# The last tile's attention scores placed ahead of the gate and feed-forward of the tile before it

## The diff under test

For tile 46 (`early`), TensorE does the scores of tile 47 between the sixth half projection and tile 46's gate. ScalarE and VectorE do the first softmax steps of tile 47 ahead of tile 46's gate steps, the row sums follow the gate's first two instructions, and the lower half of `v` comes ahead of the gate steps. The gate sums of tile 46 go to `ps_t`, the banks of the transposes, as do its turned hidden sums. In step 47 (`last`) the copy of tile 46's hidden sums comes after the copy of the high half of the probabilities, and the evacuation of tile 46's feed-forward after their low half. The two PSUM tensors change places in the allocation. All other tiles keep their order.

```diff
+        ps_t = ctx.enter_context(nc.psum_tensor("ps_t", [P, D], F32))
         ps_a = ctx.enter_context(nc.psum_tensor("ps_a", [P, 2 * D], F32))
-        ps_t = ctx.enter_context(nc.psum_tensor("ps_t", [P, D], F32))
+        ps_g2 = ps_t[:, 0:NE + NL]
+        ps_hs2 = ps_t[:, HALF:HALF + NL].bitcast(F16)
...
 # VectorE
+                if not last:
+                    if not (isinstance(j, int) and j == 0):
+                        ffn_evac(j - 1, (s + 2) % 3)
+                    shifted_scores(j)
+                    row_sums(j)
...
                 v.tensor_tensor(pT2[:, 1, :], pT, pT2[:, 0, :], ALU.subtract).then_inc(S["p_lo"], 1)
+                if last:
+                    ffn_evac(j - 1, (s + 2) % 3)
...
+                if early:
+                    shifted_scores(j + 1)
+                    low_v(j + 1)
...
                 v.tensor_reduce(nmx, lg, AX.X, ALU.max, negate=True).then_inc(S["lg"], 1)
+                if early:
+                    row_sums(j + 1)
                 dve.wait_ge(S["gexp"], j + 1)
...
-                if more:
+                if more and not early:
                     low_v(j + 1)
...
 # ScalarE
+                if not last:
+                    exponential(j)
                 place_v_hi(j, (2, 3))
...
                 a.activation(pT2[:, 0, :], pT, ACT.Copy).then_inc(S["p_hi"], 1)
+                if last:
+                    copy_hidden(j - 1, ps_hs2)
                 place_v_lo(j, (1, 2, 3))
...
+                if early:
+                    exponential(j + 1)
                 act.wait_ge(S["lg"], j + 1)
...
+                if not early:
+                    copy_hidden(j, ps_hs)
...
 # TensorE
+                if not last:
+                    scores(j, 0)
...
-                pe.wait_ge(S["c_both"], 2 * j + 2)
+                if early:
+                    scores(j + 1, 1)
+                else:
+                    pe.wait_ge(S["c_both"], 2 * j + 2)
+                gate, turned = (ps_g2, ps_hs2) if early else (ps_g, ps_hs)
```

More of the change, by code:

```diff
@@ L653, in ffn_evac, with shifted_scores @@
                     v.scalar_tensor_tensor(hs, pj[k][:, :], fac[:, 5:6], hs, ALU.mult, ALU.add).then_inc(S["fev"], 1)
[L655 to L658, removed]
+            def shifted_scores(j):
                 p3 = prob.rearrange("p (t g) -> p t g", g=32)
@@ L668, in step, with row_sums @@
                 v.tensor_tensor(p3, p3, smax[:, :, None].broadcast_to([P, 32, 32]), ALU.subtract).then_inc(S["ssub"], 1)
+            def row_sums(j):
                 dve.wait_ge(S["sexp"], j + 1)
-                v.tensor_reduce(ssum[:, :], p3, AX.X, ALU.add).then_inc(S["ssum_d"], 1)
+                v.tensor_reduce(ssum[:, :], prob.rearrange("p (t g) -> p t g", g=32), AX.X, ALU.add).then_inc(S["ssum_d"], 1)
                 dve.wait_ge(S["ssum_d"], 2 * j + 1)
@@ L674, in step @@
                 v.tensor_scalar(srec[:, :], ssum[:, :], P_SCALE, None, ALU.mult).then_inc(S["srec_d"], 1)
+            def step(j, s, ready, count, more=True):
+                make = ready is not None
+                last = isinstance(j, int) and j == NTILE - 1
+                early = isinstance(j, int) and j == NTILE - 2
+                if not last:
[3 more added lines that the diff above has]
+                    row_sums(j)
                 if more:
@@ L722, in step @@
                     split_lo(j + 2, x1T, "x1_hi", "x1_lo")
+                if early:
+                    shifted_scores(j + 1)
+                    low_v(j + 1)
+                gate, hidden = (ps_g2[:, 0:NE], ps_g2[:, NE:NE + NL]) if early else (ps_g[:, 0:NE], ps_g[:, NE:NE + NL])
                 lg, e8, p8, t8 = (moe[:, 8 * k:8 * k + 8] for k in range(4))
@@ L736, in step @@
                 dve.wait_ge(S["gate_ps"], j + 1)
-                mchain(v.tensor_scalar(lg, ps_g[:, 0:NE], fac[:, 6:7], None, ALU.mult))
+                mchain(v.tensor_scalar(lg, gate, fac[:, 6:7], None, ALU.mult))
                 v.tensor_reduce(nmx, lg, AX.X, ALU.max, negate=True).then_inc(S["lg"], 1)
+                if early:
+                    row_sums(j + 1)
                 dve.wait_ge(S["gexp"], j + 1)
@@ L753, in step @@
                 mchain(v.tensor_tensor(hsf[:, :].rearrange("p (e r) -> p e r", e=NE),
-                                       ps_g[:, NE:NE + NL].rearrange("p (e r) -> p e r", e=NE),
+                                       hidden.rearrange("p (e r) -> p e r", e=NE),
                                        w0[:, :, None].broadcast_to([P, NE, RANK]), ALU.mult))
@@ L893, in angles_of, with exponential @@
                 a.activation(expv, expv, ACT.Exp).then_inc(S["t_sin"], 1)
-            def step(j, s, make, tok, more=True):
+            def exponential(j):
                 cross(j, "scores", prob, "s_cross")
@@ L899, in step, with copy_hidden @@
                 a.activation(prob, prob, ACT.Exp, scale=fac[:, 3:4]).then_inc(S["sexp"], 1)
+            def copy_hidden(j, src):
+                act.wait_ge(S["hst_ps"], j + 1)
+                a.activation(hsT[:, :], src, ACT.Copy).then_inc(S["hst_sb"], 1)
+            def step(j, s, make, tok, more=True):
+                last = isinstance(j, int) and j == NTILE - 1
+                early = isinstance(j, int) and j == NTILE - 2
+                if not last:
+                    exponential(j)
                 place_v_hi(j, (2, 3))
@@ L927, in step @@
                     angles_of(j - 1)
-                act.wait_ge(S["hst_ps"], j + 1)
-                a.activation(hsT[:, :], ps_hs, ACT.Copy).then_inc(S["hst_sb"], 1)
+                if not early:
+                    copy_hidden(j, ps_hs)
             for j in range(NTEXT - 1):
@@ L1022, in _, with scores @@
                     spread_norm(w + 1)
-            def step(j, make, tok, more=True):
-                first = isinstance(j, int) and j == 0
+            def scores(j, ahead):
                 pe.wait_ge(S["dq_hi"], G * (j + 1))
@@ L1029, in step @@
                 pe.wait_ge(S["k_lo"], j + 1)
-                if not first:
-                    pe.wait_ge(S["hs_d"], j)
-                    pe.wait_ge(S["hst_sb"], j)
+                if not (isinstance(j, int) and j == 0):
+                    pe.wait_ge(S["hs_d"], j - ahead)
+                    pe.wait_ge(S["hst_sb"], j - ahead)
                     pe.wait_ge(S["c_both"], 2 * j)
                 attend(kT2, "scores")
+            def step(j, make, tok, more=True):
+                first = isinstance(j, int) and j == 0
+                last = isinstance(j, int) and j == NTILE - 1
+                early = isinstance(j, int) and j == NTILE - 2
+                if not last:
+                    scores(j, 0)
                 if more:
@@ L1060, in step @@
                     transposes(j + 2, "xn1", "x1t_ps")
-                pe.wait_ge(S["c_both"], 2 * j + 2)
+                if early:
[3 more added lines that the diff above has]
+                gate, turned = (ps_g2, ps_hs2) if early else (ps_g, ps_hs)
                 for k in range(KC):
                     for a, (x, y) in enumerate(PASSES):
-                        ins = t.matmul(ps_g, x2T[:, x, k, :], ga_split[:, y, k, :],
+                        ins = t.matmul(gate, x2T[:, x, k, :], ga_split[:, y, k, :],
                                        start=(k == 0 and a == 0), stop=(k == KC - 1 and a == 2))
@@ L1080, in step @@
                 pe.wait_ge(S["hs_d"], j + 1)
-                t.transpose(ps_hs, hs2[:, :, :].rearrange("p s e -> p (s e)"), ident16[:, :]).then_inc(S["hst_ps"], 1)
+                t.transpose(turned, hs2[:, :, :].rearrange("p s e -> p (s e)"), ident16[:, :]).then_inc(S["hst_ps"], 1)
                 unit(pj[1][:, :], x2T, wsplit["b"], 1, False, range(KC - 1, KC))
```

## The computation

```python
h = concat([tok(...), txt(...)], axis=1)          # 64 x 96 rows of 1024
q, k, v = (layernorm(h) @ w.T + b for w, b in ...)  # 32 heads of 32
scores = einsum('bshd,bstd->bsht', q, k) / sqrt(32) # per row: 32 x 32, over the heads
h = h + einsum('bsht,bstd->bshd', softmax(scores), v)
x = layernorm(h)
gate = softmax(x @ gate_W.T); weights, sel = top_k(gate, 2)
hid = (x @ A) * (dense(weights, sel) * 2.0)         # 8 experts of rank 8
h = h + x @ W_base.T + hid @ B
```

## Where the time went without the edit

| what | value |
|---|---|
| median of three runs | 2535.84 us (2535.25 to 2536.21) |
| the profiled execution, its time | 2535.35 us |
| its span | 2533.5 us |
| busy: PE, DVE, ACT, POOL | 2419.7, 1899.8, 1432.0, 637.3 us |
| L399, POOL, the softmax's scaling, mean of one | 1913 ns |
| L929, ACT, copy of the turned hidden sums, mean of one | 277 ns |
| L965 x45, feed-forward of tile 46, PE share of the chain | 9.71 us |
| L965 x45, feed-forward of tile 47, PE share of the chain | 10.65 us |

### One profiled run, no edit

One profiled execution on the slowest core, in us unless ns is written; L12 is line 12 of the kernel. 1 busy time (PEld: TensorE's weight loads), 2 busy tenths in 40 slices (PEclk: granted clock), 3 DMA queues, 4 the chain that ended last, 5 costly groups with the idle time before them and its releaser, 6 DMA issues.

```text
span 2533.5 us, 44647 instructions
## 1 busy us (share of the span) xinstructions
PE 2419.7 (96%) x18052; PEld 1256.7 (50%) x18052; DVE 1899.8 (75%) x2724; ACT 1432.0 (57%) x1584; POOL 637.3 (25%) x700
## 2 busy tenths in 40 slices
PE   3689999999999999999999999999999999999995
PEld 1245555455555555555555555555555555555553
DVE  6677777777777777777777777777777777777774
ACT  4756666665555555555555555555555555555552
POOL 1014544541102321132113211321132113211200
PEclk9799999999999999999999999999999999999997
DMA  7000000001000000000000000000000000000000
GB/s 306 1 17 22 21 34 30 21 21 38 17 20 29 12 15 12 20 12 15 12 20 12 15 12 20 12 15 12 20 12 14 12 20 12 14 12 20 8 9 17
DMA packets 21782, 60.71 MB, mean 24 GB/s; under 512 B 2929, under 2 KB 11249, under 8 KB 20721
## 3 DMA queue, kind: packets, MB, share of 16 engines
q1 hardware_dynamic: 19440, 51.89, 5.4%
q0 software_dynamic: 2304, 8.39, 1.0%
HBM read 32.75 MB, written 27.53 MB: 24 GB/s over the span
## 4 chain that ended last, share of the span: by engine, by line
PE 72%; DVE 14%; issue 9%; ACT 3%; POOL 2%; DMA 1%; DVEq 0%; POOLq 0%; ACTq 0%
PE pj L965 59%; PE ps_a L973 4%; PE ps_t L959 3%; PE ps_t L951 2%; DVE area L512 2%; PE ps_a L974 2%; DVE stat L492 2%; PE pj L1086 1%; PE ps_a L1065 1%; DVE area L698 1%; POOL area L399 1%; DVE area L593 1%; DVE area L517 1%; DVE area L701 1%; DVE area L679 1%
## 5 line engine op out<-in xcount | busy, mean ns | idle before, releaser
L965 PE MATMUL pj<-area 128*128 128x512 f16 x9216 | 2036.9, 381 | 24.8 <-DVE area L593 17.0
L965 PEld LDWEIGHTS pj<-area 128*128 128x128 f16 x9216 | 892.3, 98 | 1084.8 <-issue 47.0
L399 POOL TENSOR_TENSOR area<-area,smax 128x1024 f32<-128x1024 f32 x48 | 91.8, 1913 | 1292.1 <-DVE smax L674 1292.1
L840 ACT ACTIVATE area<-d_hi 32x1024 f16<-32x1024 f16 x384 | 403.2, 1050 | 7.3
L840 ACT ACTIVATE area<-area 32x1024 f16<-32x1024 f16 x380 | 400.6, 1054 | 9.4
L512 DVE STREAM_TRANSPOSE area<-pj 128x512 f32<-128x512 f32 x288 | 307.9, 1070 | 23.8 <-PE pj L965 15.7
L517 DVE SCALAR_TENSOR_TENSOR area<-area,biasT 128x1024 f32<-128x1024 f32 x144 | 205.6, 1428 | 5.2
L825 ACT ACTIVATE area<-ps_a 128x512 f32<-128x512 f32 x192 | 114.6, 597 | 165.1 <-PE ps_a L974 165.1
L653 DVE SCALAR_TENSOR_TENSOR area<-pj,fac,area 128x512 f32<-128x512 f32 x96 | 67.7, 747 | 179.0 <-PE pj L1086 179.0
L929 ACT ACTIVATE hsT<-ps_a 128x128 f16<-128x128 f16 x48 | 13.3, 277 | 324.6 <-PE ps_a L1081 324.6
L973 PE MATMUL ps_a<-area 128*128 128x64 f16 x3072 | 182.8, 190 | 14.6 <-ACT area L840 14.6
(11 more groups left out here) (170 smaller groups left out, 2199.3 us busy)
## 6 DMA issues: line engine op xcount, KB each, us to landing
out_rows<-area SPq DMA_DIRECT2D x48, 512.0 KB, 2.6
area<-in_wq SPq DMA_DIRECT2D x2, 2048.0 KB, 13.5
area<-in_wk SPq DMA_DIRECT2D x2, 2048.0 KB, 24.4
area<-in_wv SPq DMA_DIRECT2D x2, 2048.0 KB, 33.7
area<-in_wb SPq DMA_DIRECT2D x2, 2048.0 KB, 41.9
area<-in_craw SPq DMA_DIRECT2D x32, 128.0 KB, 2.1
power_tables<-area SPq DMA_DIRECT2D x8, 288.0 KB, 2.1
area<-power_tables SPq DMA_DIRECT2D x32, 72.0 KB, 1.9
```

The costliest lines, as they stand in the source:

```text
L399: g.tensor_tensor(out=p3, in0=p3, in1=srec[:, :, None].broadcast_to([P, 32, 32]), op=ALU.mult) .then_inc(S["pnorm"], 1)
L840: a.activation(diag[q, part, :, q], src[q, :].rearrange("p (t b) -> p t b", b=32), ACT.Copy)\
L965: ins = t.matmul(dst, xT[:, x, k, :], w[:, k, y, HALF * half:HALF * (half + 1)], start=(k == 0 and a == 0), stop=(stop and k == KC - 1 and ...
```

## Forecast, written ahead of the run

TensorE was taken to bound the kernel almost everywhere, except while idle during tile 47's softmax. The sum 9.50 - 0.45 - 1.65 - 0.28 + 0.25, about 7.4 us gained, led to 2528.3 us, range 2525.9 to 2530.6.

## On the chip

About level: a run takes 0.25% less time than it did.

The changed kernel takes 2528.89 us (median of 12 runs, 2527.96 to 2529.88) against 2535.27 us for the kernel before in the same comparison (12 runs, 2533.66 to 2536.21). The ratio is 0.9975, with a 95% interval of 0.9968 to 0.9983: 6.4 us less. The profiled execution has a span of 2527.6 us, against 2533.5 us before.

What follows compares the result with a forecast made beforehand.

Steps and rivals of the forecast that it cites:

- The main cause: End of kernel: TensorE idles from 2486.00 to 2500.30 during tile 47's softmax; tile 46's gate and feed-forward go under it.
- The chain's start: Tile 47's softmax, ScalarE's first copy of the scores: starts 9.50 us earlier, after the high half of v.
- The step that missed: Tile 46's gate steps on VectorE, 3.68 us, run beside GpSimd's scaling and hold the transpose back about 1.65 us.
- the gate's first two instructions: VectorE, ahead of tile 47's row sums: they lengthen the softmax's chain by about 0.45 us.
- the copies back to back: ScalarE's two copies of tile 47's scores, now without a gap: they return about 0.25 us.
- The copy of the hidden sums: ScalarE, before tile 47's last block placements: it adds 0.28 us to the chain.
- A higher clock in the context: Tile 47's context on TensorE: shorter idle stretches may keep the clock above 0.50, up to 1 us more gain.
- a low clock through tile 47's 45 feed-forward matmuls: Strongest way to the other side: they take about 19.4 us, not 10.65; time near 2537.2 us; slower had chance 0.02.

## Afterwards

### Why the prediction held, and which step of it missed

The forecast was 2528.3 us, built on a sum of 7.4 us, with 2525.9 to 2530.6 as its range. The changed kernel took 2528.89 us and gained 6.4 us. The time came out closer than the gain, and that is luck: the kernel before stood at 2535.84 us when the forecast was made and at 2535.27 us in the comparison, so the forecast time was missed by 0.6 us and the forecast gain by about 1 us.

**The main cause** was named rightly. Before, tile 47's scores stood behind tile 46's gate and feed-forward on TensorE, so TensorE first did 12.1 us of work that the softmax did not need and then idled 14.6 us while the softmax ran elsewhere. With the scores in front, this work runs inside the wait. The stretch from the sixth half projection to the context went from 28.57 to 22.13 us, which is 6.44 us, and the rest of the kernel kept its length (33.19 and 33.11 us from the context to the end). With the new banks alone and the old order, the kernel took 2534.77 us against 2535.19 us for the kernel before in that comparison (ratio 0.9999, 0.9989 to 1.0009) and the stretch stayed at 28.57 us, so the banks are no part of the cause.

**The chain's start** held. The chain is the softmax's path from ScalarE's first copy of the scores to the context. Its start was put at the end of ScalarE's copy of the high half of v, 9.50 us earlier than before. In the trace the first copy of the scores begins 3.52 us after the scores' first matmul, right behind that copy, against 1.06 us before; 12.06 us of earlier scores less these 2.46 us gives 9.60 us.

**The step that missed** is what tile 46's gate steps on VectorE cost between the row sums and the transpose of tile 47's probabilities. The forecast let these steps, 3.68 us, run beside GpSimd's scaling and charged only the 1.65 us by which they outlast it. They did not run beside it: the second of them, 128x8 elements, 0.23 us in the kernel before, took 1.92 us, to the end of the 1.91 us scaling. From the end of the row sums to the transpose it took 5.18 us, where 2.03 us had been enough before: 3.15 us, not 1.65. Without the 1.69 us by which that one step grew it would have been 1.46 us. With the scaling moved from GpSimd to VectorE the same step took 0.23 us, and the stretch became 0.42 us shorter in spite of 1.23 us more work for VectorE. That shows that GpSimd's scaling held it. The Trainium skill, in "SBUF — State Buffer", section "Who interferes with whom", says that VectorE's `tensor_scalar` can, when its operands meet certain conditions, enter a mode that needs the port pair it shares with GpSimd, and that in such a mode "Whoever issues first gets the shared pair for the whole instruction; the other **fully blocks**". The trace agrees: GpSimd began at 2483.57, the step at 2483.59, and they ended at 2485.48 and 2485.51. That the step ran in this mode, and that a port was what it waited for, no run here shows.

**Smaller terms** returned 0.57 us, over a third of that miss, which the forecast did not foresee. The row sums were ready 7.60 us after ScalarE's first copy of the scores, not the 7.95 us of the forecast (7.75 before, plus 0.45 for the gate's first two instructions, less 0.25 for the copies back to back). The two copies and the sums that follow them took 1.90 us instead of 2.20, about as forecast. The gate's first two instructions cost 0.18 us, not 0.45: the row sums wait for ScalarE's exponential, which ended at 2481.47, and the first of the two had begun at 2481.34. The copy of the hidden sums and the rest behind the transpose cost 0.16 us, not 0.28, and the chain's start brought 9.60 us, not 9.50. So the forecast of 7.4 us became 6.4: 1.50 us lost in the gate steps, 0.35, 0.12 and 0.10 us returned.

**The clock** gave neither the gain nor the loss that the forecast allowed for. A higher clock in the context was to bring up to 1 us more; the context ran at 0.50 as before, with TensorE's work in front of it in pieces at 0.52. With the transpose ahead of the gate steps, where TensorE worked without a pause from 2488.68 on, the context ran at 0.60 and took 2.57 us instead of 2.72. On the other side, a low clock through tile 47's 45 feed-forward matmuls was to stretch them to about 19.4 us; they took 10.70 us, against 10.84 in the same view of the kernel before.

**What the order on VectorE is worth.** With all gate steps first and the softmax behind them, the stretch was 22.21 us (22.13 in the changed kernel), so the softmax's place in front of the gate bought nothing: 3.4 us of earlier start were lost again, in the gate steps and in their 1.7 us behind GpSimd. With the transpose ahead of the gate steps, the stretch was 21.07 us and the kernel took 2527.54 us. There TensorE's own rest of tile 46, which waits for the end of the gate steps and ran at a granted clock of 0.50 (1.2 GHz), became the limit.

### What to carry to other kernels

Where the last tile has nothing left to overlap with, hold back independent work of the tile before it and run it in the wait; its worth is the length of the work moved, as far as the wait covers it, less all by which the chain on the other engines becomes longer. Here that was 12.06 us of work less 5.62 us, or 6.44 us. When VectorE's instructions are put into a stretch in which it used to wait for GpSimd, they may not be free: find out from a trace whether they run beside GpSimd, and put what the chain needs (here the transpose) in front of them.

### What the runs showed of the hardware

A VectorE step on 8 elements per partition, with SBUF operands, was held for a whole GpSimd instruction: 1.92 us beside the scaling, 0.23 us in three runs without that overlap. The trace of the kernel before already shows the like near its start, where VectorE's `tensor_scalar` of the first norm, 0.84 us in the mean of 96, began 0.08 us behind a GpSimd memset and ended 0.55 us after it:

```profile
32.83 3.50 POOL L386 MEMSET area<- 128x4096 f32 x1
```

```profile
32.91 3.97 DVE L500 TENSOR_SCALAR area<-area,mv,rs 128x1024 f32<-128x1024 f32 x1 [1.06 <-POOL rs L377]
```

So the hold could have been looked for before the forecast. By contrast, in the same kernel VectorE's transpose of a projection from PSUM to SBUF took 1.09 us from 824.60, as against 1.07 us in the mean of 288, although GpSimd's scaling had begun at 824.38 and ran for 1.91 us. So not every VectorE instruction is held.

TensorE's granted clock rose at different points of tile 47's feed-forward, though TensorE had done the same eight transposes and 24 gate matmuls in front of it: in the run with the scaling on VectorE, PEclk was 0.50 through the first 2.8 us of it, against 0.70 in the changed kernel, and the 45 matmuls took 11.62 us against 10.70. The window of the run with the scaling on VectorE:

```profile
2509.00:2511.80 2.80, 2.80 (x11) 1.04 (x9) 1.64 (x10) 0.39 (x2) 0.00 (x0) 0.50 0.00 0
```

and that of the changed kernel:

```profile
2511.20:2514.00 2.80, 2.80 (x14) 1.10 (x12) 1.65 (x10) 0.39 (x2) 0.00 (x0) 0.70 0.00 0
```

That alone moves a profiled span by 0.9 us, so the experiments are read by the stretch before the context, and not by the span.
